# A transformer layer with ternary weights: x tiles in a new order, FFN units inside the last attention period, 46 weight sums inside the first FFN product

### What is the reference?

```python
xn = layernorm(x)                       # x: (4, 2048, 2048) fp32
# act_quant: rows to integers of -128..127 by the row's largest absolute value
# weight_quant: scale = mean(|w|) over the WHOLE weight, entries to -1, 0, 1
q, k, v = split(act_quant(xn) @ weight_quant(w_qkv).T)      # w_qkv: (6144, 2048)
o = softmax(causal(q @ k.T / sqrt(128))) @ v                # 16 heads of 128
attn = act_quant(o) @ weight_quant(w_proj).T                # (2048, 2048)
h = gelu(act_quant(layernorm(xn)) @ weight_quant(w1).T + b1)  # w1: (8192, 2048)
ffn = act_quant(layernorm(h)) @ weight_quant(w2).T + b2     # w2: (2048, 8192)
out = x + attn + ffn
```

### What does the change do?

- The own x tiles (even ones) come first, two at a time with both quantizations; then the others, and the last four tiles (9, 11, 13, 15) are loaded, quantized and transposed inside the stretch of the first projection units. These units run in the order `FIRST`: those that need only own rows, then those that need the rest.
- The w_qkv pieces are summed in the order 3, 4, ..., 47, 0, 1, 2, and the last three are summed without overwriting them, so that they need no second load.
- 98 of the 144 other sums are done up to the end of the seventh attention period (1 beside the first units and 97 in 112 slots). The last 46 lie in the first FFN product, one every second unit from unit 22, through two buffers `sz`.
- 16 FFN units (of 128) run in slots 2 to 15 of the last attention period, with the pieces and x tiles they need; their Gelu and Square go in pairs between the slots' Exp.
- The attention output's quantization and transposition go through one buffer each (`ql`, `qy`, `qq`) in place of two, two f steps later, and the buffers of the FFN get new places.

```diff
 NPJ = 16
 N2 = 64
 LASTUNIT = (3, 5, 9, 11, 19, 19)
+FIRST = (0, 1, 4, 5, 6, 7, 10, 11, 12, 13, 14, 15, 2, 8, 16, 17, 3, 9, 18, 19)
...
+
+def early(s):
+
+    return range(16 * (s - 2) // 14, 16 * (s - 1) // 14) if s >= 2 else range(0)
+
+
+def early_gelu(s):
+
+    return range(early(s).start // 2 * 2 - 2, early(s).start // 2 * 2) if (
+        s >= 3 and early(s).start // 2 > early(s - 1).start // 2) else range(0)
+
+
+NS1 = 98
+LATE = N1 + NPJ + N2 - NS1
+
+
+def late_sum(u):
+
+    return [m for m in range(LATE) if 22 + 2 * m == u]
...
             for n in range(NA):
-                if n == 0:
-                    s.wait_ge(ld_x.sem(3), ld_x.full(3))
                 if n >= 5:
                     s.wait_ge(a_sum.sem, a_sum.at(n - 5))
                 dst = (ws + ss)[n % 5]
-                s.dma_start(out=dst[:, :], in_=wa[n, :, :]).then_inc(ld_sum.sem(n), 16)
+                s.dma_start(out=dst[:, :], in_=wa[(n + 3) % NA, :, :]).then_inc(ld_sum.sem(n), 16)
...
             def load_piece(n):
-                if n < 3:
-                    s.wait_ge(a_sum.sem, a_sum.at(45 + n))
-                else:
-                    s.wait_ge(v_tern.sem, v_tern.at(("read", n - 3, 1)))
+                s.wait_ge(v_tern.sem, v_tern.at(("read", n - 3, 1)))
                 s.dma_start(out=ws[n % 3][:, :], in_=piece_src(n)).then_inc(ld_w.sem(n), 16)
 
-            for n in range(NA):
+            for n in range(3, NA):
                 load_piece(n)
-            for n in range(NA, NA + 3):
+            for n in range(NA, NA + 7):
                 load_piece(n)
             s.wait_ge(p_u.sem, p_u.at((7, 19)))
+            s.wait_ge(st_xf.sem(6), st_xf.full(6))
             s.wait_ge(st_xf.sem(7), st_xf.full(7))
             for t in range(NT):
                 s.dma_start(out=xf[t][:, :], in_=xf_d[t, :, :]).then_inc(ld_xf.sem(t), 16)
-            for n in range(NA + 3, NA + 84):
+            for n in range(NA + 7, NA + 84):
                 load_piece(n)
...
+            store_xf(6)
+            store_xf(7)
+            g.wait_ge(a_sum.sem, a_sum.at(43))
+            for n, last in ((12, (3, 1)), (13, (5, 0)), (14, (5, 1))):
+                g.wait_ge(v_xq.sem, v_xq.at(last))
+                load_x(n)
+            g.wait_ge(a_sum.sem, a_sum.at(44))
+            load_x(15)
...
-            for n in range(N1 + NPJ + N2):
-                if n < 2:
-                    g.wait_ge(a_sum.sem, a_sum.at(43 + n))
+            for n in range(NS1):
+                if n == 0:
+                    g.wait_ge(a_sum.sem, a_sum.at(43))
+                elif n == 1:
+                    g.wait_ge(v_xq.sem, v_xq.at((7, 1)))
                 else:
                     g.wait_ge(a_sum.sem, a_sum.at(NA + n - 2))
                 g.dma_start(out=ss[n % 2][:, :], in_=piece_src(NA + n)).then_inc(ld_sum2.sem(n), 16)
-                if n >= 34 and (n - 34) % 16 == 0:
-                    store_o((n - 34) // 16)
-            store_o(7)
+                if n >= 26 and n % 14 == 12:
+                    store_o((n - 26) // 14)
...
             v.wait_ge(v_small.sem, v_small.n)
-            for n, evacs in ((0, ()), (1, (0, 1)), (2, (2, 3)), (3, (6, 7)), (4, (8, 9)), (5, ()), (6, ()),
-                             (7, ()), (8, ()), (9, ())):
-                tern_half(n, 0)
-                tern_half(n, 1)
-                for j in evacs:
-                    k_evac(0, j)
+            tern(0)
+            tern(1)
+            tern(2)
+            k_evac(0, 0)
+            tern(3)
+            k_evac(0, 1)
+            x_stats(6)
+            tern(4)
...
+            k_evac(0, 6)
+            x_scale(6)
+            bck_diag(6)
+            k_evac(0, 7)
+            x_stats(7)
+            x_quant(6)
+            x_scale(7)
+            bck_evac(6)
+            bck_diag(7)
+            v.tensor_scalar(dqv[:, 9:16:2], amq[:, 12:16], wsc[:, 0:1], None,
+                            ALU.mult).then_inc(v_small.sem, v_small.up("dqv2"))
+            x_evac(6)
+            x_quant(7)
+            k_evac(0, 2)
+            bck_evac(7)
+            k_evac(0, 8)
+            x_evac(7)
+            v.wait_ge(v_bck.sem, v_bck.n)
+            k_evac(0, 3)
+            tern(6)
+            k_evac(0, 9)
+            tern(7)
+            tern(8)
+            tern(9)
 
...
                         n = 10 + 6 * g + k // 2
-                        if n < NA:
+                        if n < NA + 4:
                             tern_half(n, k % 2)
                     for j in fillers(s):
                         if j < 4 or 6 <= j < 10:
                             k_evac(g + 1, j)
                 elif sg < NSLOT:
-                    tern_half(NA + s // 2, s % 2)
-
-            wscale_sum(2, NA + N1, NA + N1 + NPJ)
-            wscale_sum(3, NA + N1 + NPJ, 192)
-            wscale_fin(2, ac[0][:, 0:1], float(C * C), 1.0e-5)
-            wscale_fin(3, ac[1][:, 0:1], float(C * F), 1.0e-8)
-
...
+                    if s < 4:
+                        tern_half(NA + 4 + s, 0)
+                        tern_half(NA + 4 + s, 1)
+                    for u in early(s):
+                        z_evac(u)
+                    if s >= 8:
+                        tern_half(NA + 8 + (s - 8) // 2, s % 2)
+                    for u in early_gelu(s - 1):
+                        run_ext(u)
...
-            for u in range(16 * NT):
+            for u in range(early_gelu(13).stop, 14):
+                run_ext(u)
+            for u in range(16, 16 * NT):
                 f, t = divmod(u, NT)
-                if 1 <= f:
...
+                tern_half(NA + 4 * (f + 1) + t // 2, t % 2)
+                if u == 117:
+                    wscale_sum(3, NA + N1 + NPJ, 192)
+                if u == 120:
+                    wscale_fin(3, bk[6][:, 0:1], float(C * F), 1.0e-8)
+                if 3 <= f <= 10 and t == 1:
+                    qp_scale(f - 3)
+                if 3 <= f <= 10 and t == 7:
+                    qp_quant(f - 3)
                 z_evac(u)
-                if u >= 2:
-                    run_ext(u - 2)
+                run_ext(u - 2)
...
             a.wait_ge(v_small.sem, v_small.at("dqv"))
-            for n, j in enumerate((4, 5, 10, 11, 12, 13, 14, 15, 16, 17, 18, 19)):
+            qv_evac(0, 4)
+            x_center(6)
+            qv_evac(0, 5)
+            qv_evac(0, 10)
+            x_scaled(6)
+            x_center(7)
+            qv_evac(0, 11)
+            qv_evac(0, 12)
+            qv_evac(0, 13)
+            x_scaled(7)
+            for j in (14, 15, 16, 17):
                 qv_evac(0, j)
-                if n < 10:
-                    sum_b(n)
+            sum_b(0)
+            a.wait_ge(v_small.sem, v_small.at("dqv2"))
+            qv_evac(0, 18)
+            qv_evac(0, 19)
...
-                if sg < NSLOT:
-                    for n in range(10 + 134 * sg // 128, 10 + 134 * (sg + 1) // 128):
+                if sg < 112:
+                    for n in range(1 + (NS1 - 1) * sg // 112, 1 + (NS1 - 1) * (sg + 1) // 112):
                         sum_b(n)
                 if g < 7:
                     for j in fillers(s):
                         if 4 <= j < 6 or j >= 10:
                             qv_evac(g + 1, j)
...
+                elif sg < NSLOT:
+                    for u in early_gelu(s):
+                        gelu(u)
+                        square(u)
 
...
-            for u in range(16 * NT):
+            for u in range(early_gelu(15).stop, 16 * NT):
                 f, t = divmod(u, NT)
                 gelu(u)
                 square(u)
...
+                for m in late_sum(u):
+                    piece_sum(NA + NS1 + m, sz[m % 2], ld_sum3.sem(m), ld_sum3.full(m))
+                if 3 <= f <= 10 and t == 2:
+                    qp_scaled(f - 3)
+                if 4 <= f <= 11 and t == 5:
                     for hh in range(2):
-                        q = f - 2
+                        q = f - 4
                         a.wait_ge(p_xp.sem, p_xp.at((q, hh)))
                         a.activation(xp[q][:, hh * 1024:(hh + 1) * 1024], bt[2 + hh][:, :], AF.Copy,
                                      scale=1.0).then_inc(a_xp.sem, a_xp.up((q, hh)))
...
+            def ffn_unit(u):
+                f, t = divmod(u, NT)
+                if u < 2:
+                    te.wait_ge(v_small.sem, v_small.at(("wsc", 2)))
+                elif u < 16:
+                    te.wait_ge(v_z.sem, v_z.at(divmod(u - 2, NT)))
+                elif u < 22:
+                    if u == 21:
+                        te.wait_ge(a_o.sem, a_o.at(NSLOT - 1))
+                else:
+                    te.wait_ge(v_z.sem, v_z.at(divmod(u - 6, NT)))
+                if f == 0:
+                    te.wait_ge(ld_xf.sem(t), ld_xf.full(t))
+                acc = ac[u % 2] if u < 16 else bk[(u - 16) % 6]
...
+                elif sg < NSLOT:
+                    for u in early(s):
+                        ffn_unit(u)
```

(153 more changed lines are left out.)

409 lines of the change are left out of this document (202 added, 207 removed).

### Where does the old version spend its time?

How to read it: one execution, slowest core, us unless ns; L and a number is a source line. 1 busy time by engine, 2 the same in 40 slices (tenths; PEclk the granted TensorE clock), 3 DMA queues, 4 the chain that set the end, 5 groups by cost and what they waited for, 6 DMA issues and landing times.

```text
span 2258.2 us, 35955 instructions; the slowest of 8 cores (2237.7 to 2258.2 us)
## 1 busy us (share of the span) xinstructions
PE 1906.7 (84%) x11992; PEld 1065.6 (47%) x11992; DVE 1280.8 (57%) x2247; ACT 1069.5 (47%) x1621; POOL 363.3 (16%) x544
## 2 busy tenths in 40 slices
PE   1222679999999999997589999999888989999997
PEld 0211355756667574755334444444445434444443
DVE  5993336555565655545538888777856234536351
ACT  4987255666666665666635555444478300000000
POOL 0100000010110101011111111111122331414140
PEclk9555799999999999997689999999999989999998
DMA  9989776676776756668836666555799786666561
GB/s 311 320 293 303 265 242 237 230 252 224 257 248 245 250 207 244 249 215 263 284 115 214 212 212 205 200 205 203 233 298 319 232 293 196 217 196 214 190 220 37
DMA packets 90020, 527.84 MB, mean 234 GB/s; under 512 B 12528, under 2 KB 12784, under 8 KB 38640
## 3 DMA queue, kind: packets, MB, share of 16 engines
q1 hardware_dynamic: 38448, 264.42, 35.4%
q0 software_dynamic: 46784, 244.35, 31.1%
q10 hardware_dynamic: 4608, 16.78, 2.8%
HBM read 475.17 MB, written 50.33 MB: 233 GB/s over the span
## 4 chain that ended last, share of the span: by engine, by line
PE 67%; DMA 14%; DVE 7%; issue 6%; ACT 4%; SPq 2%; DVEq 0%; ACTq 0%; POOL 0%; POOLq 0%
PE bk L1231 20%; PE bk L1273 17%; PE ac L1101 9%; PE ac L1116 7%; DMA ss<-w 6%; PE ac L1109 4%; PE bk L1249 3%; DMA ql<-h_d 2%; DMA ws<-wa 2%; PE tp L1149 2%; PE sp L1136 2%; PE op L1162 2%; DMA ws<-w 1%; SPq L349 1%; DVE mx L693 1%
## 5 line engine op out<-in xcount | busy, mean ns | idle before, releaser
L1273 PE MATMUL bk<-w2q,hqT 128*128 128x512 bf16 x2048 | 453.8, 383 | 19.2 <-DVE w2q L519 13.1
L1231 PE MATMUL bk<-wr,xf 128*128 128x512 bf16 x2048 | 445.5, 380 | 1.1 <-DVE wsc L532 1.1
L869 ACT ACTIVATE ss<-ss 128x2048 f32<-128x2048 f32 x162 | 309.1, 1908 | 90.4 <-DMA ss<-w 82.9
L1273 PEld LDWEIGHTS bk<-w2q,hqT 128*128 128x128 bf16 x2048 | 201.7, 99 | 270.9 <-issue 37.8
L1231 PEld LDWEIGHTS bk<-wr,xf 128*128 128x128 bf16 x2048 | 200.4, 98 | 242.2 <-issue 3.9
L943 ACT ACTIVATE pr<-sp,nb,qs 128x2048 bf16<-128x2048 f32 (+7 forms) x128 | 167.6, 1310 | 192.6 <-DVE nb L696 189.1
L693 DVE TENSOR_REDUCE mx<-sp 128x1 f32<-128x2048 f32 (+7 forms) x128 | 173.7, 1357 | 144.8 <-PE sp L1137 144.1
L516 DVE TENSOR_SCALAR w2n<-ws,wsc 128x1024 int16<-128x1024 f32 x128 | 119.0, 930 | 224.3 <-PE bk L1273 167.7
L1116 PE MATMUL ac<-wq,xqT 128*128 128x256 bf16 x2048 | 233.7, 274 | 12.8 <-ACT vv L925 12.5
L1101 PE MATMUL ac<-xqT,wq 128*128 128x512 bf16 x1024 | 234.5, 385 | 4.8 <-DVE wq L519 3.0
L1116 PEld LDWEIGHTS ac<-wq,xqT 128*128 128x128 bf16 x2048 | 198.8, 98 | 38.3 <-issue 15.2
(11 more groups left out here) (141 smaller groups left out, 2187.4 us busy)
## 6 DMA issues: line engine op xcount, KB each, us to landing
ss<-w POOLq DMA_DIRECT2D x128, 1024.0 KB, 7.0
ws<-w SPq DMA_DIRECT2D x128, 1024.0 KB, 5.6
ws<-wa SPq DMA_DIRECT2D x78, 1024.0 KB, 8.2
ss<-wa SPq DMA_DIRECT2D x18, 1024.0 KB, 13.3
xs<-x_all POOLq DMA_DIRECT2D x16, 1024.0 KB, 15.8
ss<-wp POOLq DMA_DIRECT2D x16, 1024.0 KB, 6.7
h_d<-hr POOLq DMA_DIRECT2D x128, 128.0 KB, 4.1
ws<-wp SPq DMA_DIRECT2D x16, 1024.0 KB, 10.1
```

Of the source, the lines that this page charges most:

```text
L869: a.activation(buf[:, :], buf[:, :], AF.Abs, accum_out=cs[:, n:n + 1]).then_inc(a_sum.sem, a_sum.up(n))
L1231: m = te.matmul(bk[u % 6][:, :], xf[t][:, cc * P:(cc + 1) * P], wr[f % 2][:, cc * 512:(cc + 1) * 512], start=(cc == 0), stop=(cc == CC - 1))
L1273: m = te.matmul(bk[t][:, :], hqT[q][t][:, (fc % 16) * P:(fc % 16 + 1) * P], w2q[n % 4][:, e * 512:(e + 1) * 512], start=(fc == 0), stop=(f ...
```

### How fast was the old version?

| | us |
|---|---|
| time, median of 3 | 2256.68 (2255.64 to 2257.09) |
| the profiled execution: its time | 2259.77 |
| its span on the slowest core | 2258.2 |
| spans of all cores | 2237.7 to 2258.2 |
| TensorE busy (matmuls) | 1906.7 (84%) |
| VectorE busy | 1280.8 (57%) |
| ScalarE busy | 1069.5 (47%) |

### What happened to the run time?

The kernel now needs 1.0% less time.

| | before | after |
|---|---|---|
| time, median | 2256.89 us (4 runs) | 2234.57 us (2232.54 to 2237.18, 4 runs) |
| ratio to before | | 0.9895 (95% interval 0.9879 to 0.9911) |
| span of the slowest core, profiled execution | 2258.2 us | 2235.0 us |

The kernel became 1.05% faster: 22 us in place of the 62 forecast, and outside the range of 2165 to 2228 us.

A forecast was written before the change was run, and what follows sets the result against it. It took the DMA engines to bind up to the first unit and TensorE the first FFN product; gains of 13 + 3 + 7 + 4 + 57 - 22 = 62 us gave 2195 us, between 2165 and 2228 us.

The forecast's parts named there:

- five stretches: First phase, first units, attention, last period and first FFN product, each with its own limit; 62 us gained in all.
- the charge for the sums: First FFN product: 46 sum pieces add 150 GB/s to 195, and two buffers make sums wait; 22 us lost.
- Up to the first unit: First phase, bound by the DMA engines: four x tiles, 4.2 MB at 0.31 MB per us, leave; 13 us gained.
- First projection units: ScalarE waits for sum pieces; nine sums go, but four tiles pass through three engines there: 3 us gained.
- Seven attention periods: 717 us with TensorE busy for 683.84; fewer sums return only part of 33 us idle: 7 us gained.
- Last attention period: 98 us before; with sixteen FFN units added, 94 us expected: 4 us gained.
- the 85 us said: Last attention period: TensorE's work, 28 us at full clock plus 57 us for sixteen FFN units.
- the 9 us left for idle time: Last attention period: idle time of dependent slots and table loads of 1.28 us, within the 94 us expected.
- The slower rival of the forecast: First FFN product: 90 units at 4.5, not 3.55 us; late x tiles add 20 us; about 2278 us; chance of slower 0.03.

### Why was the prediction wrong?

The forecast was a gain of 62 us from five stretches; measured were 22 us (2256.89 to 2234.57).

**The main cause.** The first FFN product was forecast to shrink by 35 us: 57 us for 16 units that move elsewhere, less 22 us for the traffic of 46 weight sums. It grew by 2.5 us, from 451.2 to 453.7. The units gave what was said: without the sums, and with the loads named below issued earlier, the product took 394.1 us, 57.1 less. The sums took it back, through a load that the change does not add. During the product VectorE also reads eight row tiles of the attention output, which GpSimd loads in its order, about one unit (3.5 us) ahead of VectorE's use. With the sum pieces in the same queue and on the same DMA engines such a load is issued later, at VectorE's use, and takes 11.2 us in place of 5.5 (medians). VectorE stands for it, 89.7 us in eight waits against 12.2 before; of the 9.7 us that each wait grew, the longer load is 5.7 and the later issue the rest. No run shows what part of the later issue is due to the traffic and what part to ScalarE's added work, on which GpSimd waits before it issues a store or a sum piece. Behind the wait in VectorE's order lies the rounding of the weight pieces, so TensorE idles 39.9 us, and its granted clock is 0.95 in the product in place of 1.00: the same matmuls are busy for 414.1 us, against 394.0 without sums and with the loads in time. With these loads issued four units earlier and nothing else changed, the product took 410.0 us and the kernel 2192.7 us.

**The failed step** is the charge for the sums, "I charge 22 us". It priced them as volume, 345 GB/s asked for, and with it a wait of ScalarE for its own piece; the wait of VectorE for the row tiles stood at nothing. With the row tiles loaded earlier the sums cost 15.9 us (410.0 against 394.1), at 337 GB/s and a DMA share of 0.99 in the middle of the product, and 18.7 us of VectorE's waits for row tiles are still in that, so the volume by itself costs at most 15.9: that part was near. The other 43.7 us are a third party's wait, of VectorE and not of ScalarE. ScalarE too stood for its pieces, 51.1 us in 20 waits, but no wait of TensorE names it. The line that gave it away stood in the waits of the kernel before (eight waits, 12.2 us in all): a wait above zero there means that the load has no slack, and that each further microsecond of it falls on an engine that is busy for 338 of the product's 455 us and makes the weight pieces that TensorE needs.

**Up to the first unit: 22.8 us in place of 13.** The forecast took the loads of four x tiles, 4.2 MB, out of this stretch. They left it only in part: their loads are issued behind the last sum pieces, at 201.1 to 203.9 us, and take 16.5 us (median), still ahead of the first unit at 222.0. They stand there in the place of two reloads and one later sum piece. The kernel before up to its last sum, then the kernel after:

```profile
DMA packets 11091, 73.75 MB, mean 309 GB/s; under 512 B 1344, under 2 KB 1600, under 8 KB 2624
xs<-x_all POOLq DMA_DIRECT2D x16, 1024.0 KB, 15.8
```

```profile
DMA packets 10607, 70.17 MB, mean 325 GB/s; under 512 B 1296, under 2 KB 1552, under 8 KB 2576
xring<-x_all POOLq DMA_DIRECT2D x12, 1024.0 KB, 15.2
xlate<-x_all POOLq DMA_DIRECT2D x4, 1024.0 KB, 16.5
```

The volume fell by 3.6 MB, 11.6 us at the 309 GB/s before, which is near the 13. The forecast left out the rate. It rose from 309 to 325 GB/s, 11 us more (70.17 MB in 227 and in 216 us): the DMA share rose from 0.94 to 0.98, and the kernel before had a 6 us slice at 96 GB/s in this stretch. Why the rate rose was not tested.

The forecast also let the three dropped reloads and the late tiles cancel. With the three reloads put back beside the late tiles the first unit started only 1.1 us later but the attention 7.2 us, and the kernel's ratio to the kernel before was 0.9930 in place of 0.9895, with intervals that overlap.

**First projection units: -0.5 us in place of 3.** The stretch took 82.9 us before and 83.3 after, so the late tiles cost all that the nine sums taken out of it and the dropped reloads gave back. With the three reloads put back it took 89.4 us; what the late tiles cost by themselves was not measured.

**Seven attention periods: 6.3 us in place of 7.** The size came out, and TensorE's idle time fell from 29.7 to 23.3 us as was said; that fewer sums are the reason was not tested.

**Last attention period: 4.5 us longer in place of 4 shorter.** The forecast set its start at 1048 us by the end of a slot; by the scores it starts at 1039.2 and took 107.0 us, 111.5 after. TensorE's work came out near the 85 us said (90.9 us busy at a clock of 0.94). The step that failed is the 9 us left for idle time (94 less 85): it was 21 us (112 less 90.9). Its two largest parts are waits for VectorE's copies of transposed probabilities and for ScalarE's Exp:

```profile
PE tp L1319 <- DVE pT L796: 13.1, 9, 3.5
PE sp L1306 <- ACT pr L1114: 6.7, 4, 4.2
```

The table loads of ScalarE, at each turn between Exp and Gelu, cost little: with Exp in place of the early Gelu, which takes them all out, ScalarE was busy 17.5 us less, and the period took 109.2 us in the mean of the eight cores against 110.0 after the change. A part is VectorE's order: it reads each early unit ahead of the copies and waits 28.4 us for these units. With these reads one slot later TensorE's waits for the copies fell to 3.4 us and the mean period to 105.8 us; in the kernel's time this was not settled, and what makes up the rest of the 21 us stays open.

The slower rival of the forecast, in which ScalarE, the h stores and TensorE fall into step with late sum loads, did not come: TensorE's waits in the product name the ternary pieces alone.

### What carries over to other kernels?

When traffic is added to a stretch, list the loads that are already waited for there, and how far ahead each is issued; the in-order engine that waits for one without slack can cost more than the bytes themselves. Here the added sums cost the product 58.2 us with eight loads where the change has them, at their use, and 15.9 us with these issued four units earlier. Moving them was worth 47 us of the kernel's 2257 (ratios 0.9895 and 0.9688), about twice the gain of the whole change. This is also a rule of the Trainium skill ("DMA: Bandwidth & Descriptors", section "Rules for kernel authors": issue the DMA early and wait on its semaphore late), and the runs agree: the same load, 13.9 us long, cost VectorE 18.7 us in eight loads when it was issued four units earlier and 89.7 us, at 11.2 us long, when it was issued at its use.

### What did the runs show of the hardware?

- TensorE ran at its full clock (1.00, that is 2.4 GHz) and was busy for 250 of 257 us while the DMA engines were at a share of 0.99 and moved 337 GB/s, so full DMA engines alone left it within 7 us of busy throughout. The Trainium skill ("DMA: Bandwidth & Descriptors", section "Where 436 GB/s comes from") puts the HBM limit of one core at about 358 GB/s; the trace comes within 6% of it, with all eight cores running.
- With 15 waits of up to 4.1 us, 39.9 us in all, behind VectorE's eight waits for row tiles, the granted clock was 0.95 on average, and the same matmuls were busy for 414.1 us in place of 394.0 at a clock of 1.00.
- A load of 512 KB took a median of 4.3 us where the DMA engines moved 207 GB/s (without the 46 sums), 11.2 us at 282 GB/s (with them) and 13.9 us at 330 GB/s (with them, these loads issued earlier), all eight cores running.
- Each of the 13 changes between Exp and Gelu in the last attention period shows one ACT_TABLE_LOAD of 1.28 us, and the next activation starts right behind it. The Trainium skill ("ScalarE: Activation LUTs", section "What ACT_TABLE_LOAD costs") gives 1283 ns for the load, as here, and a drain of some 1380 ns on top, of which this trace shows nothing, so here the measured 1.3 us count:

```profile
1040.12 0.36 ACT L1124 ACTIVATE os<-op,rinv 128x128 bf16<-128x128 f32 x1
1040.49 1.28 ACT L1096 ACT_TABLE_LOAD   x1
1041.79 0.63 ACT L1096 ACTIVATE hr<-zz 128x512 bf16<-128x512 f32 x1
```
